# Denominators of a cross-attention kernel: first and last key tile added into the run sums on GpSimd

## The chip, the cores and the metric

One Trainium2 chip, all 8 cores. Every core runs the same program on its own half of one batch entry's queries. No core talks to another. The metric is the device time in microseconds of the slowest core.

## What is computed

Grouped-query cross attention with low-rank additions on each projection, in float32: 4 batch entries, 512 queries and 1601 keys each, width 1024, 32 query heads that share 8 key/value heads of width 32.

```python
def _lora_linear(x, W, A, B):
    return x @ W + SCALING * (x @ A @ B)
q = _lora_linear(hidden_states, Wq, Aq, Bq).reshape(bsz, q_len, NH, HD)
k = _lora_linear(traces, Wk, Ak, Bk).reshape(bsz, t_len, NKV, HD)
v = _lora_linear(traces, Wv, Av, Bv).reshape(bsz, t_len, NKV, HD)
...
scores = jnp.einsum('bhqd,bhtd->bhqt', q, k) / jnp.sqrt(jnp.asarray(HD, q.dtype))
attn = jax.nn.softmax(scores, axis=-1)
context = jnp.einsum('bhqt,bhtd->bhqd', attn, v)
...
out = _lora_linear(context, Wo, Ao, Bo)
return hidden_states + out
```

What matters here is the softmax: the exponentials of the scores are multiplied with the values (the context), and their sum over all 1601 keys (the denominator) divides the context.

## The kernel before

**Stages.** A core has 256 queries. First it forms the queries, then keys and values (up to about 125 us), then it goes through the 8 key/value heads one after the other (n = 0 to 7, some 23 to 25 us each), and at last it forms the output product. In the last two heads, parts of the output product (`o_product`, L1007) fill the gaps of TensorE in place of the next head's first scores.

**One head.** 4 query heads x 256 queries give 1024 columns. The keys lie in 13 tiles of 128 (t = 0 to 12); `KEY_ORDER` puts the short one, of 65 keys, at t = 0. A head has 13 slots, one per tile. In each slot TensorE (PE) writes two halves of 512 scores (`second_scores`, L960) into one of three PSUM banks, and ScalarE (ACT) turns them into exponentials, `probs[:, t, :]` (`exp`, L596). In the same slots PE writes the first scores of a later head (`first_scores`, L947, 128 pairs in all, 16 a head and three of the slots with two), of which VectorE (DVE) takes the maximum (`read_pair`, L714).

**Contexts and denominators.** Both accumulate in one PSUM bank. The context of a tile is four 128x256 float32 products with the values (`context_tile`, L974), for the four query heads, on four strips of 32 columns of the array. A denominator block is the same four products with a matrix of ones (`denominators`, L988). The profile counts two MATMUL records for each float32 product, so a tile or a block is "x8". They don't run slot by slot but in batches behind slots 5, 8, 10, 13 and 16, where slots 13 and 16 are slots 0 and 3 of the next head (`CONTEXTS`, `BLOCKS`, `batch`).

**Run sums.** A block per tile would be 13 blocks. So GpSimd (POOL) adds tiles of `probs` into three run sums of 128x1024, and one block serves each run: `RUNS` = (1, 2, 5, 8), (3, 4, 6, 9), (7, 10, 11). Tiles 0 and 12 are in no run and have blocks of their own, which makes 5 blocks a head. The first add of a run is of two `probs` tiles, the others add to `run_sum`. Adds of tiles 5, 6, 8 and 9 (`BY_DMA`) are not computed by POOL: it only issues an accumulating DMA of 512 KB (L449), which must wait until the earlier one of the same run has landed. `ADD_ORDER` is POOL's program order over the others: tiles 2, 4, 5, 6, 8, 9, 10, 11. Between them stand `divide` (L456, behind tile 5) and `attn_low` (L460, behind tile 9) of the head before.

**Waits.** POOL's first add of run j waits until PE has read the run sum of the head before (`denom_done`). PE's block waits until the last tile of its run is in (`summed`). ACT's `copy_context` in slot 3 waits until all blocks of the head before are done. `exp(n, t)` waits until context and sum of the head before have read the same `probs` tile. `attn_low` waits for `attn_high`, which ACT does behind `exp` of slot 9.

```python
CONTEXTS = {5: (0, 1, 2), 8: (3, 4, 5, 6), 10: (7, 8), NT: (9, 10, 11), NT + 3: (12,)}
BLOCKS = {10: ((None, 0),), NT: ((0, None),), NT + 3: ((None, 12), (1, None), (2, None))}
```

SyncE's queue loads the stacks of head n + 3 (`q_stack`, `k_stack`, six loads, about 1 MB) once slot 12 of head n < 5 has its scores.

Of the kernel before, what the change touches and what calls it, by code (L numbers as in the profile page):

```python
# [8 lines left out]
ALU = mybir.AluOpType  # L9
# [4 lines left out]
NH, NKV, R = 32, 8, 16  # L14
# [18 lines left out]
NT = -(-T // P)  # L33
# [41 lines left out]
SUMMED = {t for r in RUNS for t in r}  # L75


def added_up_to(tile):

    run = next(j for j, r in enumerate(RUNS) if tile in r)  # L80
    tile = max(tile, RUNS[run][1])
    if tile in BY_DMA:
        return "moved", run, 16 * (1 + sum(t in BY_DMA for r, t in ADD_ORDER[:ADD_ORDER.index((run, tile))] if r == run))
    return "added", run, 1 + sum(t not in BY_DMA for _, t in ADD_ORDER[:ADD_ORDER.index((run, tile))])
# [5 lines left out]
BLOCK_ORDER = [block for at in sorted(BLOCKS) for block in BLOCKS[at]]  # L90
RUN_BLOCK = {run: i for i, (run, _) in enumerate(BLOCK_ORDER) if run is not None}
SINGLE_BLOCK = {tile: i for i, (_, tile) in enumerate(BLOCK_ORDER) if tile is not None}
NB = len(BLOCK_ORDER)
assert [t for at in sorted(CONTEXTS) for t in CONTEXTS[at]] == list(range(NT))
assert sorted([*SUMMED, *SINGLES]) == list(range(NT)) and sorted(SINGLE_BLOCK) == sorted(SINGLES)
assert sorted(RUN_BLOCK) == list(range(len(RUNS)))
# [3 lines left out]
DIVIDE_BEHIND, LOW_BEHIND = 5, 9  # L100
# [51 lines left out]
def rows_of(t):  # L152
    return P if t < NT - 1 else TL


def build(nc, xT, x, ctxT, wkv_in, fold_a_in, fold_b_in, wq, aq, bq, wo, ao, bo, out):
# [11 lines left out]
    with ExitStack() as ctx:  # L168
# [123 lines left out]
        def summed(n, tile):  # L292

            how, run, count = added_up_to(tile)
# [115 lines left out]
        def _(pool):  # L410
# [405 lines left out]
        def _(pe):  # L816
# [162 lines left out]
            def denominators(n, block):  # L979
                run, tile = block  # L980
# [126 lines left out]
```

## Time and profile before

| | |
|---|---|
| median of the runs | 330.95 us (lowest 330.34) |
| the profiled execution's own time | 330.52 us |
| its span, slowest core (core 4) | 328.7 us |
| spans of the eight cores | 327.0 to 328.7 us |
| PE busy | 313.7 us (95%) |
| DVE / ACT / POOL busy | 204.7 / 189.8 / 134.6 us |
| granted TensorE clock, per core | 0.995 to 1.000 |

The span runs from the first to the last instruction; the execution's time is 1.8 us longer. Busy PE is not PE at its peak, since matmuls are pipelined and each record is longer than the time it takes from its neighbours: a batch is therefore read by the chain of work, which gives each group of matmuls only the time by which it moves the end. Times in rows are microseconds from the span's start, those of one instruction in a grouped row nanoseconds.

### The profile page before, as it was taken

What the parts mean: (1) busy time and instruction counts of PE and PEld (TensorE: products, weight loads), DVE (VectorE), ACT (ScalarE), POOL (GpSimd) and SP (SyncE); (2) the same over time, 40 slices, a digit from 0 to 9 for tenths busy, and PEclk for the clock granted to TensorE, in tenths of its full rate; (3) what the DMA queues carried; (4) which work ended last, traced back from release to release, by engine and by line L of the source; (5) the groups of instructions that cost most, each with busy time, mean ns of one, the idle gap of its engine ahead of it and who ended that gap; (6) DMA issues with size and microseconds to landing.
All of it is one profiled execution on the core that took longest, in us unless ns stands there. A gap on an engine that the chain in (4) does not pass through costs nothing.

```text
span 328.7 us, 6047 instructions; the slowest of 8 cores (327.0 to 328.7 us)
## 1 busy us (share of the span) xinstructions
PE 313.7 (95%) x2404; PEld 231.2 (70%) x2404; DVE 204.7 (62%) x274; ACT 189.8 (58%) x368; POOL 134.6 (41%) x105
## 2 busy tenths in 40 slices
PE   3999979999999899999999999999999999999995
PEld 2899858999999777665665665666656555666674
DVE  2467796423839997767776676768767675540063
ACT  4464564542822038666776876857856777865610
POOL 2000310210410113575477387466466745746610
PEclk9999999999999999999999999999999999999999
DMA  6999626899475000593891991973995806936734
GB/s 151 307 271 321 198 65 163 289 228 262 162 151 140 0 0 2 109 191 83 158 195 28 174 204 37 191 158 64 177 240 124 162 0 128 198 126 115 143 100 158
DMA packets 22635, 49.07 MB, mean 149 GB/s; under 512 B 2768, under 2 KB 12496, under 8 KB 22608
## 3 DMA queue, kind: packets, MB, share of 16 engines
q1 hardware_dynamic: 18000, 31.92, 34.9%
q0 software_dynamic: 4608, 16.78, 27.7%
q8 instruction: 19, 0.31, 0.4%
q14 instruction: 8, 0.07, 0.1%
HBM read 23.82 MB, written 3.15 MB: 82 GB/s over the span
## 4 chain that ended last, share of the span: by engine, by line
PE 83%; ACT 4%; DVE 4%; DMA 4%; SPq 3%; issue 1%; ACTq 0%
PE first L947 17%; PE bank L960 15%; PE bank L974 15%; PE first L1007 7%; PE first L820 7%; PE bank L988 5%; PE bank L850 4%; PE bank L860 3%; PE first L860 3%; SPq L365 2%; DMA wq_raw<-in_wq 2%; DMA wo_raw_early<-in_wo 2%; ACT probs L596 2%; PE first L850 2%; PE bank L862 2%; PE first L862 1%
## 5 line engine op out<-in xcount | busy, mean ns | idle before, releaser
L714 DVE TENSOR_REDUCE part_max<-first 128x1 f32<-128x804 f32 x128 | 121.7, 987 | 34.0 <-PE first L947 32.6
L596 ACT ACTIVATE probs<-bank 128x512 f32<-128x512 f32 (+1 forms) x208 | 110.2, 599 | 45.8 <-PE bank L960 35.5
L947 PE MATMUL first<-k_stack,q_stack 96*128 96x402 f32 x256 | 74.0, 370 | 1.1 <-DVE part_max L714 0.9
L960 PE MATMUL bank<-q_stack,k_stack 128*128 128x512 f32 (+1 forms) x208 | 72.4, 412 | 2.3 <-ACT probs L596 2.3
L451 POOL TENSOR_TENSOR run_sum<-probs 128x1024 f32<-128x1024 f32 x24 | 59.6, 2485 | 32.9 <-ACT probs L596 32.9
L947 PEld LDWEIGHTS first<-k_stack,q_stack 96*128 96x128 f32 x256 | 42.1, 189 | 27.3 <-DVE part_max L714 15.7
L974 PE MATMUL bank<-probs,values 128*32 128x256 f32 (+1 forms) x832 | 53.2, 384 | 0.0
L960 PEld LDWEIGHTS bank<-q_stack,k_stack 128*128 128x128 f32 (+1 forms) x208 | 38.0, 185 | 15.8 <-ACT probs L596 10.9
L449 POOL DMA_DIRECT2D run_sum<-probs x32 | 27.7, 867 | 40.8 <-DMA run_sum<-probs 30.8
L974 PEld LDWEIGHTS bank<-probs,values 128*32 128x32 f32 (+1 forms) x832 | 23.0, 109 | 23.2 <-ACT probs L596 8.3
L418 POOL TENSOR_TENSOR values<-v_parts 128x256 f32<-128x256 f32 (+1 forms) x13 | 9.6, 743 | 64.0 <-ACT v_parts L535 64.0
L820 PE MATMUL first<-x_parts,chunk 128*128 128x256 f32 x192 | 28.8, 315 | 6.2 <-ACT chunk L484 5.4
L820 PEld LDWEIGHTS first<-x_parts,chunk 128*128 128x128 f32 x192 | 27.6, 221 | 7.1 <-DVE x_parts L651 4.2
L850 PE MATMUL bank<-chunk,wkv 128*128 128x384 f32 (+2 forms) x168 | 28.0, 318 | 1.9 <-DVE chunk L685 1.6
L850 PEld LDWEIGHTS bank<-chunk,wkv 128*128 128x128 f32 x168 | 25.3, 188 | 4.0 <-DVE wkv L696 3.8
L685 DVE TENSOR_TENSOR chunk<-ctx_raw,chunk 128x256 fp32r<-128x256 f32 (+2 forms) x36 | 15.8, 502 | 18.3 <-ACT chunk L515 18.3
L860 PE MATMUL bank<-wkv,chunk 128*128 128x512 f32 (+1 forms) x64 | 23.6, 396 | 0.0
L451 POOL TENSOR_TENSOR run_sum<-run_sum,probs 128x1024 f32<-128x1024 f32 x8 | 19.8, 2480 | 1.1
L425 POOL TENSOR_TENSOR chunk<-ctx_raw,chunk 128x384 fp32r<-128x384 f32 x4 | 4.1, 1016 | 35.9 <-ACT chunk L515 35.9
L862 PE MATMUL bank<-wkv,chunk 128*128 128x256 f32 (+1 forms) x64 | 17.9, 280 | 0.0
L646 DVE TENSOR_TENSOR chunk<-wq_raw,chunk 128x1024 fp32r<-128x1024 f32 (+2 forms) x10 | 10.1, 1012 | 10.6 <-ACT chunk L487 7.4
L515 ACT ACTIVATE chunk<-ctx_raw 128x384 fp32r<-128x384 f32 (+2 forms) x40 | 15.8, 460 | 1.5 <-DMA ctx_raw<-in_ctxT 1.5
(85 smaller groups left out, 330.7 us busy)
## 6 DMA issues: line engine op xcount, KB each, us to landing
run_sum<-probs POOLq DMA_DIRECT2D x32, 512.0 KB, 5.6
k_stack<-keys SPq DMA_DIRECT2D x24, 201.0 KB, 4.2
wq_raw<-in_wq SPq DMA_DIRECT2D x7, 512.0 KB, 7.5
ctx_raw<-in_ctxT SPq DMA_DIRECT2D x16, 192.0 KB, 7.3
q_stack<-q_scr SPq DMA_DIRECT2D x24, 128.0 KB, 4.4
wo_raw<-in_wo SPq DMA_DIRECT2D x5, 512.0 KB, 6.0
wq_raw<-in_wkv SPq DMA_DIRECT2D x8, 256.0 KB, 8.5
ctx_raw<-in_ctxT SPq DMA_DIRECT2D x16, 128.0 KB, 2.7
```

Of the source, the lines that this page charges most:

```text
L449: nc.gpsimd.dma_start(run_sum[:, j, :], probs[:, tile, :], accum_op=ALU.add).then_inc(moved[j], 16)
L451: nc.gpsimd.tensor_tensor(run_sum[:, j, :], probs[:, run[0], :] if i == 1 else run_sum[:, j, :], probs[:, tile, :], ALU.add).then_inc(adde ...
L596: nc.scalar.activation(probs[0:rows, t, h * BANK:(h + 1) * BANK], second[j % NSB][0:rows, :], ACT.Exp, scale=SCALE).then_inc(exp_done, 1)
L714: nc.vector.tensor_reduce(part_max[:, u, half:half + 1], first[:, 2 * half:2 * half + 2, 0:CH], AX.XY, ALU.max).then_inc(first_read, 1)
L820: last = nc.tensor.matmul(q_bank[m // 2][:, m % 2 * QN:(m % 2 + 1) * QN], wq_parts[:, k % WQ_PARTS, wp, m * P:(m + 1) * P], x_parts[:, k, ...
L850: last = nc.tensor.matmul(bank[K_BANKS[c][m]][:, 0:n], wkv[:, k, wp, m * P:(m + 1) * P], x[:, xp, k, 0:n], start=k == 0 and i == 0, stop=k ...
L860: nc.tensor.matmul(target[0:rows, :], x[:, 0, k, t0:t0 + rows], wkv[:, k, :, KV:2 * KV], start=k == 0, stop=k == KT - 1)
L862: last = nc.tensor.matmul(target[0:rows, 0:KV], x[:, 1, k, t0:t0 + rows], wkv[:, k, 0, KV:2 * KV], start=False, stop=k == KT - 1, skip_gro ...
L947: last = nc.tensor.matmul(first[:, c, 0:CH], q_stack[n % NS][0:S3, u * P:(u + 1) * P], k_stack[n % NS][0:S3, c * CH:(c + 1) * CH], start=T ...
L960: nc.tensor.matmul(second[j % NSB][0:rows_of(kt), :], k_stack[n % NS][:, kt * P:kt * P + rows_of(kt)], q_stack[n % NS][:, h * BANK:(h + 1) ...
L974: last = nc.tensor.matmul(context_ps[h * HD:(h + 1) * HD, :], values[0:rows, n, kt, :], probs[0:rows, t, h * QN:(h + 1) * QN], start=t == ...
L1007: nc.tensor.matmul(o_bank[u], attn_parts[:, k, xp, qt * P:(qt + 1) * P], wo_parts[k][:, wp, nn * BANK:(nn + 1) * BANK], start=k == 0 and i ...
```

## The change

Tiles 0 and 12 go into the run sums, both by a computed add on POOL: `RUNS` = (1, 2, 0, 5, 8), (3, 4, 6, 9), (7, 10, 11, 12). No DMA is added. In heads 0 to 6 three blocks are left of five, all in the batch behind slot 16: the block of run 0 ahead of the context of tile 12, the other two behind it. Context tile 6 goes from the batch behind slot 8 to that behind slot 10. POOL's order becomes 2, 0, 5, 4, 6, 8, 10, 9, 11, 12, with `divide` behind tile 6 and `attn_low` behind tile 8. The last head keeps its old runs and its five blocks (`LAST_...`), now all in the tail behind its contexts; its POOL order is 2, 4, 5, 6, 8, 10, 9, 11.

```diff
-RUNS = ((1, 2, 5, 8), (3, 4, 6, 9), (7, 10, 11))
-SINGLES = (0, 12)
+RUNS = ((1, 2, 0, 5, 8), (3, 4, 6, 9), (7, 10, 11, 12))
 BY_DMA = (5, 6, 8, 9)
-ADD_ORDER = ((0, 2), (1, 4), (0, 5), (1, 6), (0, 8), (1, 9), (2, 10), (2, 11))
+ADD_ORDER = ((0, 2), (0, 0), (0, 5), (1, 4), (1, 6), (0, 8), (2, 10), (1, 9), (2, 11), (2, 12))
...
+LAST_ALONE = (0, 12)
+LAST_RUNS = tuple(tuple(t for t in r if t not in LAST_ALONE) for r in RUNS)
+LAST_ADD_ORDER = ((0, 2), (1, 4), (0, 5), (1, 6), (0, 8), (2, 10), (1, 9), (2, 11))
+LAST_BLOCKS = ((None, 0), (None, 12), (0, None), (1, None), (2, None))
...
-CONTEXTS = {5: (0, 1, 2), 8: (3, 4, 5, 6), 10: (7, 8), NT: (9, 10, 11), NT + 3: (12,)}
-BLOCKS = {10: ((None, 0),), NT: ((0, None),), NT + 3: ((None, 12), (1, None), (2, None))}
+CONTEXTS = {5: (0, 1, 2), 8: (3, 4, 5), 10: (6, 7, 8), NT: (9, 10, 11), NT + 3: (12,)}
+BLOCKS = {NT + 3: (0, 1, 2)}
...
-DIVIDE_BEHIND, LOW_BEHIND = 5, 9
+DIVIDE_BEHIND, LOW_BEHIND = 6, 8
...
                 if i == 1 and n >= 1:
-                    pool.wait_ge(denom_done, (n - 1) * NB + RUN_BLOCK[j] + 1)
+                    pool.wait_ge(denom_done, (n - 1) * NB + BLOCK_ORDER.index(j) + 1)
...
-                    if t in SUMMED:
-                        act.wait_ge(*summed(n - 1, t))
-                    else:
-                        act.wait_ge(denom_done, (n - 1) * NB + SINGLE_BLOCK[t] + 1)
+                    act.wait_ge(*summed(n - 1, t))
...
             def batch(n, at):
+                for run in BLOCKS.get(at, ())[:1]:
+                    denominators(n, run)
                 for t in CONTEXTS.get(at, ()):
                     context_tile(n, t)
-                for which in BLOCKS.get(at, ()):
-                    denominators(n, which)
+                for run in BLOCKS.get(at, ())[1:]:
+                    denominators(n, run, stop=run == BLOCK_ORDER[-1])
...
-            for which in BLOCKS[NT + 3][:-1]:
-                denominators(NKV - 1, which)
+            for run, tile in LAST_BLOCKS[:-1]:
+                denominators(NKV - 1, run, tile)
             for u in range(UN):
                 o_product(u, O_TILES)
-            denominators(NKV - 1, BLOCKS[NT + 3][-1])
+            denominators(NKV - 1, *LAST_BLOCKS[-1], stop=True)
```

**POOL, one middle head.** Program order on GpSimd of before, from the add of tile 2 on (tiles 2 and 4; 5; divide; 6, 8, 9; attn_low; 10; 11):

```order
L451 TENSOR_TENSOR run_sum<-probs 128x1024 x2
L449 DMA run_sum<-probs 128x1024
L456 TENSOR_TENSOR attn<-context 128x256
L449 DMA run_sum<-probs 128x1024 x3
L460 TENSOR_TENSOR attn_parts<-attn,attn_parts 128x256
L451 TENSOR_TENSOR run_sum<-probs 128x1024
L451 TENSOR_TENSOR run_sum<-run_sum,probs 128x1024
```

The same head in the changed kernel (tiles 2; 0; 5; 4; 6; divide; 8; attn_low; 10; 9; 11 and 12):

```order
L456 TENSOR_TENSOR run_sum<-probs 128x1024
L456 TENSOR_TENSOR run_sum<-run_sum,probs 65x1024
L453 DMA run_sum<-probs 128x1024
L456 TENSOR_TENSOR run_sum<-probs 128x1024
L453 DMA run_sum<-probs 128x1024
L461 TENSOR_TENSOR attn<-context 128x256
L453 DMA run_sum<-probs 128x1024
L465 TENSOR_TENSOR attn_parts<-attn,attn_parts 128x256
L456 TENSOR_TENSOR run_sum<-probs 128x1024
L453 DMA run_sum<-probs 128x1024
L456 TENSOR_TENSOR run_sum<-run_sum,probs 128x1024 x2
```

Two adds are new, and the DMA of tile 9 has moved from ahead of `attn_low` to behind the add of tile 10.

**PE, from the batch behind slot 13 to that behind slot 16.** Program order on TensorE of before; the batch behind slot 13 is the first two rows, that behind slot 16 the last three:

```order
L974 MATMUL bank<-probs,values 32x256 x12
L988 MATMUL bank<-run_sum,ones 32x256 x4
L947 MATMUL first<-k_stack,q_stack 128x402 x2
L960 MATMUL bank<-q_stack,k_stack 128x512 x2
L947 MATMUL first<-k_stack,q_stack 128x402 x2
L960 MATMUL bank<-q_stack,k_stack 128x512
L947 MATMUL first<-k_stack,q_stack 128x402 x2
L960 MATMUL bank<-q_stack,k_stack 128x512 x3
L947 MATMUL first<-k_stack,q_stack 128x402 x2
L974 MATMUL bank<-probs,values 32x256 x4
L988 MATMUL bank<-probs,ones 32x256 x4
L988 MATMUL bank<-run_sum,ones 32x256 x8
```

And in the changed kernel:

```order
L976 MATMUL bank<-probs,values 32x256 x12
L949 MATMUL first<-k_stack,q_stack 128x402 x2
L962 MATMUL bank<-q_stack,k_stack 128x512 x2
L949 MATMUL first<-k_stack,q_stack 128x402 x2
L962 MATMUL bank<-q_stack,k_stack 128x512
L949 MATMUL first<-k_stack,q_stack 128x402 x2
L962 MATMUL bank<-q_stack,k_stack 128x512 x3
L949 MATMUL first<-k_stack,q_stack 128x402 x2
L989 MATMUL bank<-run_sum,ones 32x256 x4
L976 MATMUL bank<-probs,values 32x256 x4
L989 MATMUL bank<-run_sum,ones 32x256 x8
```

One block is gone from the batch behind slot 13; the batch behind slot 16 has the same 16 products, and its third group, the block of run 1, begins two groups into it as before.

**PE, the tail.** Program order of before, from the last head's contexts 9 to 11 on:

```order
L974 MATMUL bank<-probs,values 32x256 x12
L988 MATMUL bank<-run_sum,ones 32x256 x4
L974 MATMUL bank<-probs,values 32x256 x4
L988 MATMUL bank<-probs,ones 32x256 x4
L988 MATMUL bank<-run_sum,ones 32x256 x4
L1007 MATMUL first<-wo_in_keys,attn_parts 128x512 x12
L988 MATMUL bank<-run_sum,ones 32x256 x4
```

And in the changed kernel:

```order
L976 MATMUL bank<-probs,values 32x256 x16
L989 MATMUL bank<-probs,ones 32x256 x8
L989 MATMUL bank<-run_sum,ones 32x256 x8
L1010 MATMUL first<-wo_in_keys,attn_parts 128x512 x12
L989 MATMUL bank<-run_sum,ones 32x256 x4
```

One more block (tile 0) stands in the tail, which came behind slot 10 before; run 1's block is still the last one ahead of the 12 products of L1007.

## Rows read from the trace of the kernel before

**Rows 1.** The page, part 1: busy time, share of the span, instructions.

```profile
PE 313.7 (95%) x2404; PEld 231.2 (70%) x2404; DVE 204.7 (62%) x274; ACT 189.8 (58%) x368; POOL 134.6 (41%) x105
```

**Rows 2.** Busy time of each engine in one period, head 4 into 5.

```profile
core 4: us, PE busy (x) PEld busy (x) DVE busy (x) ACT busy (x) POOL busy (x), PEclk, DMA share, GB/s
...
224.10:247.40 23.30, 22.96 (x207) 14.07 (x210) 16.57 (x21) 16.27 (x34) 14.45 (x11) 1.00 0.82 177
```

**Rows 3.** Chain of work, 223 to 247 us: start, us on the chain, what.

```profile
228.98 1.86 PE bank L974 x32
...
233.91 0.43 PE bank L988 x8
...
237.78 1.43 PE bank L974 x24
...
243.07 0.57 PE bank L974 x8
243.64 1.29 PE bank L988 x24
```

**Rows 4.** Timeline of ACT, head 4 into 5: start, us, instruction [idle before].

```profile
231.76 1.09 ACT L596 ACTIVATE probs<-bank 128x512 f32<-128x512 f32 x2 [1.27 <-PE bank L960]
...
233.19 1.07 ACT L596 ACTIVATE probs<-bank 128x512 f32<-128x512 f32 x2
...
240.56 3.21 ACT L596 ACTIVATE probs<-bank 128x512 f32<-128x512 f32 x6 [2.09 <-PE bank L960]
```

**Rows 5.** Timeline of DVE, the same stretch.

```profile
231.45 2.06 DVE L714 TENSOR_REDUCE part_max<-first 128x1 f32<-128x804 f32 x2 [0.91 <-PE first L947]
...
240.25 3.85 DVE L714 TENSOR_REDUCE part_max<-first 128x1 f32<-128x804 f32 x4 [1.59 <-PE first L947]
```

**Rows 6.** Timeline of POOL: first two adds of head 0, then head 4.

```profile
128.37 4.82 POOL L451 TENSOR_TENSOR run_sum<-probs 128x1024 f32<-128x1024 f32 x2 [5.33 <-ACT probs L596]
...
226.16 0.86 POOL L449 DMA_DIRECT2D run_sum<-probs  x1
226.76 1.02 POOL L456 TENSOR_TENSOR attn<-context 128x256 f32<-128x256 f32 x1
...
231.39 0.86 POOL L449 DMA_DIRECT2D run_sum<-probs  x1 [2.65 <-DMA run_sum<-probs]
235.13 0.85 POOL L449 DMA_DIRECT2D run_sum<-probs  x1 [2.88 <-DMA run_sum<-probs]
...
242.94 2.38 POOL L451 TENSOR_TENSOR run_sum<-probs 128x1024 f32<-128x1024 f32 x1 [1.34 <-ACT probs L596]
```

**Rows 7.** Timeline of POOL, the values' adds, of 128 and of 65 rows.

```profile
112.93 0.74 POOL L418 TENSOR_TENSOR values<-v_parts 128x256 f32<-128x256 f32 x1 [4.95 <-ACT v_parts L535]
...
122.31 0.73 POOL L418 TENSOR_TENSOR values<-v_parts 65x256 f32<-65x256 f32 x1 [4.37 <-ACT v_parts L535]
```

**Rows 8.** Line L449, landing of its DMAs: the issue at 226.16, then all 32.

```profile
DMA to landing us min/median/max: 4.7/4.7/4.7
...
DMA to landing us min/median/max: 4.5/5.6/6.7
```

**Rows 9.** Timeline of head 6, DVE and POOL: Wo's low parts and adds.

```profile
278.50 1.23 DVE L758 TENSOR_TENSOR wo_in_keys<-wo_raw,wo_in_keys 128x1024 fp32r<-128x1024 f32 x1 [3.26 <-ACT wo_in_keys L551]
...
285.66 3.20 POOL L451 TENSOR_TENSOR run_sum<-run_sum,probs 128x1024 f32<-128x1024 f32 x1
...
286.91 3.04 DVE L758 TENSOR_TENSOR wo_in_keys<-wo_raw,wo_in_keys 128x1024 fp32r<-128x1024 f32 x1 [0.29 <-ACT wo_in_keys L551]
```

**Rows 10.** Timeline of the last head and the tail.

```profile
304.48 0.42 ACT L609 ACTIVATE attn_parts<-attn 128x256 fp32r<-128x256 f32 x1
304.79 1.32 ACT L596 ACTIVATE probs<-bank 128x512 f32<-128x512 f32 x2
...
306.84 0.85 POOL L449 DMA_DIRECT2D run_sum<-probs  x1 [2.91 <-DMA run_sum<-probs]
...
312.66 0.61 PE L988 MATMUL bank<-run_sum,ones 128*32 128x256 f32 x8
```

More of the change, by code:

```diff
@@ L78, in added_up_to @@
-def added_up_to(tile):
-    run = next(j for j, r in enumerate(RUNS) if tile in r)
-    tile = max(tile, RUNS[run][1])
+LAST_ALONE = (0, 12)
+LAST_RUNS = tuple(tuple(t for t in r if t not in LAST_ALONE) for r in RUNS)
+LAST_ADD_ORDER = ((0, 2), (1, 4), (0, 5), (1, 6), (0, 8), (2, 10), (1, 9), (2, 11))
+LAST_BLOCKS = ((None, 0), (None, 12), (0, None), (1, None), (2, None))
+def added_up_to(tile, last):
+    runs, order = (LAST_RUNS, LAST_ADD_ORDER) if last else (RUNS, ADD_ORDER)
+    run = next(j for j, r in enumerate(runs) if tile in r)
+    if tile == runs[run][0]:
+        tile = runs[run][1]
@@ L82, in added_up_to @@
     if tile in BY_DMA:
-        return "moved", run, 16 * (1 + sum(t in BY_DMA for r, t in ADD_ORDER[:ADD_ORDER.index((run, tile))] if r == run))
-    return "added", run, 1 + sum(t not in BY_DMA for _, t in ADD_ORDER[:ADD_ORDER.index((run, tile))])
-CONTEXTS = {5: (0, 1, 2), 8: (3, 4, 5, 6), 10: (7, 8), NT: (9, 10, 11), NT + 3: (12,)}
-BLOCKS = {10: ((None, 0),), NT: ((0, None),), NT + 3: ((None, 12), (1, None), (2, None))}
+        return "moved", run, 16 * (1 + sum(t in BY_DMA for r, t in order[:order.index((run, tile))] if r == run))
@@ L89 @@
+    return "added", run, 1 + sum(t not in BY_DMA for _, t in order[:order.index((run, tile))])
+CONTEXTS = {5: (0, 1, 2), 8: (3, 4, 5), 10: (6, 7, 8), NT: (9, 10, 11), NT + 3: (12,)}
+BLOCKS = {NT + 3: (0, 1, 2)}
 BATCH_SLOTS = {at % NT for at in (*CONTEXTS, *BLOCKS)}
-BLOCK_ORDER = [block for at in sorted(BLOCKS) for block in BLOCKS[at]]
-RUN_BLOCK = {run: i for i, (run, _) in enumerate(BLOCK_ORDER) if run is not None}
-SINGLE_BLOCK = {tile: i for i, (_, tile) in enumerate(BLOCK_ORDER) if tile is not None}
+BLOCK_ORDER = [run for at in sorted(BLOCKS) for run in BLOCKS[at]]
@@ L93 @@
 NB = len(BLOCK_ORDER)
 assert [t for at in sorted(CONTEXTS) for t in CONTEXTS[at]] == list(range(NT))
[L95 to L96 removed]
+assert sorted(t for r in RUNS for t in r) == list(range(NT)) and sorted(BLOCK_ORDER) == list(range(len(RUNS)))
+assert sorted([*LAST_ALONE, *(t for r in LAST_RUNS for t in r)]) == list(range(NT))
 COPY_SLOT = 3
 RECIP_SLOTS = (4, 5, 6)
[L100 removed]
+DIVIDE_BEHIND, LOW_BEHIND = 6, 8
@@ L292, in summed @@
         def summed(n, tile):
-            how, run, count = added_up_to(tile)
+            how, run, count = added_up_to(tile, n == NKV - 1)
             if how == "moved":
@@ L440, in add_tile @@
             def add_tile(n, j, tile):
-                run = RUNS[j]
-                i = run.index(tile)
+                run = (LAST_RUNS if n == NKV - 1 else RUNS)[j]
+                i, rows = run.index(tile), rows_of(KEY_ORDER[tile])
                 if i == 1 and n >= 1:
-                    pool.wait_ge(denom_done, (n - 1) * NB + RUN_BLOCK[j] + 1)
+                    pool.wait_ge(denom_done, (n - 1) * NB + BLOCK_ORDER.index(j) + 1)
                 pool.wait_ge(exp_done, exps(n, tile))
@@ L450, in add_tile @@
                 else:
-                    nc.gpsimd.tensor_tensor(run_sum[:, j, :], probs[:, run[0], :] if i == 1 else run_sum[:, j, :],
-                                            probs[:, tile, :], ALU.add).then_inc(added, 1)
+                    so_far = probs[:, run[0], :] if i == 1 else run_sum[:, j, :]
+                    nc.gpsimd.tensor_tensor(run_sum[0:rows, j, :], so_far[0:rows], probs[0:rows, tile, :],
+                                            ALU.add).then_inc(added, 1)
             def divide(n):
@@ L463, in _ @@
             for n in range(NKV):
-                for i, (j, tile) in enumerate(ADD_ORDER):
+                for i, (j, tile) in enumerate(LAST_ADD_ORDER if n == NKV - 1 else ADD_ORDER):
                     add_tile(n, j, tile)
-                    if (n, i) == (0, 1):
+                    if (n, tile) == (0, 4):
                         add_values(NT - 1)
@@ L977, in context_tile, with denominators @@
                 last.then_inc(context_done, 1)
-            def denominators(n, block):
-                run, tile = block
+            def denominators(n, run, tile=None, stop=False):
                 if run is None:
```

7 lines of the change are left out of this document (3 added, 4 removed).

## The prediction

> **What bounds the kernel now.** I read the page first. TensorE is busy for 95% of the span, the other engines for 41 to 62% [rows 1]. Those shares don't say what one denominator block costs, so I took one head period by stretches: 23.3 us, TensorE's granted clock at its full level (2.4 GHz), PE busy 22.96 us, ACT 16.27, DVE 16.57, POOL 14.45 [rows 2]. The other heads from 0 to 5 look the same; 6 and 7, with output products in their gaps, are a little longer. The chain of work over one period runs almost wholly through PE, and in it the batches stand with what each adds to the end [rows 3]: 32 records 1.86 us, 24 records 1.43 us, so 8 records (one tile or one block) 0.43 us; the block behind slot 10 shows 0.43 us as well, and the three behind slot 16 1.29 us. The last look was at the engines that PE feeds. ACT sits idle 1.27 us behind the batch of slot 8 and 2.09 us behind that of slot 13 [rows 4], DVE 0.91 and 1.59 us [rows 5], each released by PE. So at these two places PE is what everybody waits for.
>
> **What is removed.** In heads 0 to 6 two blocks go, 14 in all: 14 x 0.43 = 6.02 us of PE work on the chain. Where they go matters. The batch behind slot 8 loses one tile (it moves to slot 10, where the block of tile 0 leaves, so that batch keeps its length). The batch behind slot 13 loses its block. Behind slot 16 the same four groups stay. Is a shorter batch worth its full length? It is as long as ACT and DVE are still idle behind it: 1.27 - 0.43 = 0.84 and 0.91 - 0.43 = 0.48 us at slot 8, 1.66 and 1.16 us at slot 13. The smallest remainder is DVE's 0.48 us, so I count all 0.86 us per head: a period of 22.4 us. In the last head slot 8 also loses a tile, and the block of tile 0 comes back in the tail; run 0's block only moves. That is nothing there in sum.
>
> **What is added on POOL.** Seven heads get two more computed adds. Two adds back to back take 4.82 us, so one is 2.41 us [rows 6]. The add of tile 0 covers 65 rows; that saves nothing, since 65 rows take 0.73 us where 128 take 0.74 [rows 7]. A DMA issue takes 0.6 us from POOL (226.16 to 226.76), `divide` 1.02, and I take the same for `attn_low` [rows 6]. POOL's work in a head becomes 6 x 2.41 + 4 x 0.6 + 2 x 1.02 = 18.9 us of 22.4. That hides behind PE only if nobody waits for it, so I put its order on the clock, in the times of head 4 before, less 0.43 us behind slot 8 and 0.86 us behind slot 13.
> - Tile 2 of the next head: its exponentials released the add at 242.94, so 242.1 now. The add must also wait for the block of run 0, which is now behind slot 16: batch at 243.07 - 0.86 = 242.2, first group 0.57 [rows 3], so 242.8, 0.7 us late. In this head's own times: 220.4.
> - Tiles 2 and 0 until 225.2, DMA 5, tile 4 until 228.2, DMA 6, `divide` until 229.8. DMA 8 needs DMA 5 landed: 225.2 + 4.7 [rows 8] + 0.5 (from that landing at 230.86 to the issue at 231.39 [rows 6, 8]) = 230.4.
> - `attn_low` waits for ACT's work behind slot 9: 231.76 + 1.09 - 0.43 + 0.42 = 232.8 [rows 4, 10], done at 233.9. The exponentials of tile 10 end at 233.19 + 1.07 - 0.43 = 233.8 [rows 4]. So POOL has caught up, with 1.8 us idle ahead of `attn_low`.
> - Tile 10 until 236.4, DMA 9, tiles 11 and 12 until 241.8; next head's first add at 242.8. Another 1.0 us idle: 2.8 us per head are left.
> - Who waits behind this? PE's block of run 2 comes at about 243.6, 1.8 us after tile 12 is in. ACT needs the sum of tile 12 only for the same slot a head later. Cost 0; with POOL's idle gone each microsecond more would be paid in every head.
>
> **DMA 9 is late next.** It was issued at 235.13 [rows 6]; behind the add of tile 10 it goes out at 236.4. Landings take 4.5 to 6.7 us, median 5.6 [rows 8], and about 0.5 until the waiter runs: 242.5, at worst 243.6. PE wants run 1 at 243.64 + 0.43 - 0.86 = 243.2. So 0 per head at the median, 0.4 at worst, 2.8 us over seven heads. I take 0, as DMA 9 now goes out 6 us behind DMA 8 and has no second transfer of its kind beside it; the stack loads that do run beside it keep me from certainty.
> In the tail: ACT's work behind slot 9 ends at 304.90 - 0.43, tile 10's exponentials at 304.79 + 1.32 - 0.43 = 305.7 [rows 10], the add at 308.3, and DMA 9 goes out then instead of at 306.84. With the lone landing of 4.5 us and 0.5: 313.3; with 6.7: 315.5. PE reaches run 1's block at 312.66 as before (slot 8 gives 0.43, tile 0's block takes it) [rows 10]. PE then stands in front of 12 output products that it could do. I take 0.6 us, nearest to the short landing, since no other big transfer runs there; the bounds are 0 and 2.8.
>
> **Sum.** 330.52 (the profiled execution's own time) - 6.0 + 0.6 = 325.1 us. The median is 0.4 us above that execution; I say 325.3.
>
> **Rivals.**
> - *Run 1's transfer holds PE* (0.14): 0.4 us in seven heads and 2.8 in the tail take back 5.6 of 6.0: up to 330, about 328 in the middle. For it: the later issue, beside 1 MB of stack loads in heads 0 to 4. Against: 0.7 us slack at the median landing.
> - *The blocks were hidden anyway* (0.07): ACT and DVE set the pace, PE only idles more: 330.5 + 0.6 = 331. Against: both wait for PE behind the two batches [rows 4, 5].
> - *POOL becomes the bound, slower* (0.04): an add beside the wrong DVE work took 3.20 us [rows 9]. Six such a head are 4.7 us more against 2.8 idle: period 24.3, seven times 1.0 over today's: 337.5. It decides from an add of 2.41 + (2.8 + 0.86) / 6 = 3.0 us. Against: the 2.41 us were taken beside DVE's maxima, which read PSUM.
> - *Collisions in head 6* (0.05): there DVE splits Wo beside the adds; such an instruction takes 1.23 us alone and took 3.04 beside an add of 3.20 [rows 9]. With tiles 11 and 12 both added late in the head, two of them can each hold POOL up by at most their 1.2 us: 241.8 + 2.4 is 0.6 us past 243.6, in one head: 325.9.
> The Trainium skill ("SBUF — State Buffer", "Who interferes with whom") says that a DVE instruction with two SBUF inputs and a GpSimd one that reads SBUF block each other for the whole instruction. By that rule it is these collisions that cost, and the heads without such DVE work lose nothing; the stretched pair in the trace agrees.
> - *Over 2%* (0.06): each batch also has about 0.14 us that is not its products (1.43 - 3 x 0.43) [rows 3], and PE waits at its ends. If 0.15 us per head of that goes too: 325.3 - 1.0 = 324.3 or just under.
> - The forecast has 0.64, with a range of its own of 324.6 to 326.3.
>
> **Numbers.** 2% of 330.95 is 6.6 us, about what a measurement of this kernel can tell from no change. Only the last rival gets to 324.3: faster 0.06. Slower needs 337.6: 0.02, the worse half of POOL as the bound. Within 2%: 0.92. The range 324.3 to 328.6 leaves out the hidden blocks, POOL as the bound, the upper part of the held PE, and the fringe below.
>
> **What would show it.** Period: 22.4 us in heads 1 to 5. Batches on the chain of 1.43 us behind slots 5, 8, 10 and 13. ACT idle near 0.8 behind slot 8 and 1.7 behind slot 13. POOL's first add of a head released by PE's block, DMA 9 behind tile 10's add with no PE wait behind slot 16, and in the tail one short wait of PE for it. The prediction is wrong if PE waits for `run_sum` in every head, if adds grow over 3 us, or if the period stays above 23.

## The result, and the profile after

| | before | changed |
|---|---|---|
| median | 330.34 us (329.76 to 330.95) | 327.07 us (326.31 to 327.43) |
| ratio | | 0.990, interval 0.987 to 0.993 |
| profiled execution, its span (core 4 in both) | 330.52, 328.7 us | 327.43, 325.6 us |
| POOL busy | 134.6 us | 167.8 us |

3.3 us faster by the ratio, 3.1 by the spans. A fourth run of the kernel before, at 363.42 us, was in the slow state of the chip and is left out. The sum had said 5.4 us. So the time is inside the range of 324.3 to 328.6 us, but outside the forecast's own 324.6 to 326.3, and over 2 us of the gain are missing.

The page, part 1, answers to [rows 1]:

```profile
PE 308.8 (95%) x2292; PEld 227.4 (70%) x2292; DVE 201.5 (62%) x274; ACT 189.6 (58%) x368; POOL 167.8 (52%) x119
```

To see where the missing time went, I cut both traces at the same instruction, the first product of the batch behind slot 5, in each head. Busy time by stretch of the changed kernel, one line for each period (window, its length, PE, PEld, DVE, ACT and POOL busy, granted clock, share of the DMA engines, GB/s):

```profile
131.02:154.19 23.17, 22.16 (x191) 13.40 (x194) 16.21 (x20) 15.81 (x33) 20.30 (x12) 1.00 0.67 135
154.19:176.57 22.38, 22.03 (x190) 13.51 (x194) 16.56 (x21) 16.23 (x34) 18.39 (x13) 1.00 0.68 141
176.57:198.95 22.38, 22.03 (x191) 13.51 (x194) 16.56 (x21) 16.23 (x34) 19.30 (x13) 1.00 0.70 140
198.95:221.31 22.36, 22.01 (x191) 13.52 (x194) 16.56 (x21) 16.22 (x34) 19.25 (x13) 1.00 0.69 141
221.31:245.01 23.70, 22.26 (x191) 13.39 (x194) 16.56 (x21) 16.23 (x34) 20.53 (x13) 1.00 0.79 175
245.01:267.38 22.37, 22.03 (x191) 13.51 (x194) 16.57 (x21) 16.22 (x34) 17.99 (x12) 1.00 0.51 96
267.38:292.75 25.37, 24.84 (x199) 15.38 (x202) 11.14 (x12) 19.07 (x37) 18.63 (x13) 1.00 0.64 146
```

And of the kernel before, its first, fifth and last period:

```profile
131.18:154.35 23.17, 22.82 (x206) 14.02 (x210) 16.21 (x20) 15.81 (x33) 13.67 (x10) 1.00 0.66 135
...
224.12:247.37 23.25, 22.91 (x206) 14.02 (x210) 16.57 (x21) 16.22 (x34) 14.40 (x11) 1.00 0.82 177
...
270.62:296.00 25.38, 25.29 (x214) 15.96 (x218) 12.95 (x12) 19.30 (x37) 15.34 (x11) 1.00 0.65 146
```

Four periods of the changed kernel have the 22.4 us of the forecast. Three don't: the first has 23.17 us as before, the fifth 23.70 where it had 23.25, the last 25.37 where it had 25.38. Against 0.86 us saved in each, that is 0.86, 1.3 and 0.85 us lost: 3.0 us. The other cores lose in the same three periods: over the eight, the first takes 22.8 to 23.4 us, the fifth 22.6 to 24.2, the last 25.1 to 25.4.

**The four good ones.** ACT and DVE behind the batches of slots 8 and 13, timeline of head 4, answer to [rows 4, 5]:

```profile
228.22 2.06 DVE L716 TENSOR_REDUCE part_max<-first 128x1 f32<-128x804 f32 x2 [0.49 <-PE first L949]
...
228.53 1.09 ACT L598 ACTIVATE probs<-bank 128x512 f32<-128x512 f32 x2 [0.84 <-PE bank L962]
...
236.58 3.86 DVE L716 TENSOR_REDUCE part_max<-first 128x1 f32<-128x804 f32 x4 [1.16 <-PE first L949]
...
236.90 3.21 ACT L598 ACTIVATE probs<-bank 128x512 f32<-128x512 f32 x6 [1.66 <-PE bank L962]
```

0.84 and 1.66 us on ACT, 0.49 and 1.16 on DVE: what was left after taking 0.43 off each. The blocks paid their full length.

**Heads 0 and 4.** The chain of work of the changed kernel in head 4 (start, us on the chain, what):

```profile
229.96 1.07 ACT probs L598 x2
231.63 1.87 issue
233.49 7.96 DMA run_sum<-probs
241.50 1.07 PE bank L989 x16
```

Its POOL timeline, answering to [rows 6]:

```profile
223.14 0.87 POOL L453 DMA_DIRECT2D run_sum<-probs  x1 [0.55 <-POOL run_sum L456]
...
228.27 1.20 POOL L453 DMA_DIRECT2D run_sum<-probs  x1
...
231.17 2.38 POOL L456 TENSOR_TENSOR run_sum<-probs 128x1024 f32<-128x1024 f32 x1 [0.30 <-ACT probs L598]
233.49 0.87 POOL L453 DMA_DIRECT2D run_sum<-probs  x1
234.10 5.22 POOL L456 TENSOR_TENSOR run_sum<-run_sum,probs 128x1024 f32<-128x1024 f32 x2
240.08 2.36 POOL L456 TENSOR_TENSOR run_sum<-probs 128x1024 f32<-128x1024 f32 x1 [0.76 <-PE bank L989]
```

The exponentials of tile 10 release the add at 231.17, DMA 9 goes out behind it at 233.49, and its landing takes 8.0 us; no landing of this core before took more than 6.7 [rows 8]. In head 0 it is 7.7 us. PE stands with the context of tile 12 done and waits for run 1. The same wait in the timeline of PE, head 0 and head 4:

```profile
150.68 1.07 PE L989 MATMUL bank<-run_sum,ones 128*32 128x256 f32 x16 [0.66 <-DMA run_sum<-probs]
...
241.50 1.07 PE L989 MATMUL bank<-run_sum,ones 128*32 128x256 f32 x16 [1.10 <-DMA run_sum<-probs]
```

POOL itself is in time: tile 12 is in at 239.3, and the next add starts at 240.08 because PE's block of run 0 releases it. In heads 1, 2, 3 and 5 DMA 9 lands after 5.5, 5.5, 5.7 and 4.5 us.

SyncE's queue says what runs beside it:

```profile
233.66 1.27 SPq L376 DMA_DIRECT2D q_stack<-q_scr  x3
234.97 3.92 SPq L369 DMA_DIRECT2D k_stack<-keys  x3
238.94 48.38 SPq L363 DMA_DIRECT2D wo_raw<-in_wo  x5
```

The stack loads start 0.2 us behind DMA 9 (they used to start 1.8 us behind it, at 236.90 against 235.13), and in head 4 two Wo loads of 512 KB follow. But that alone doesn't set these two heads apart, for in heads 1 to 3 the stack loads start as close. Head 3, timelines of POOL and SyncE, and the landing of this DMA:

```profile
211.15 0.87 POOL L453 DMA_DIRECT2D run_sum<-probs  x1
...
211.30 1.26 SPq L376 DMA_DIRECT2D q_stack<-q_scr  x3
...
DMA to landing us min/median/max: 5.7/5.7/5.7
```

What head 0 has besides is DMA 8: it goes out only 4.0 us ahead of DMA 9 (138.94 and 142.94) and lands after 6.6, so both are under way for 2.6 us. In heads 1 to 4 the distance is 6.1, 4.8, 5.2 and 5.2 us, and they overlap by 0.6 to 1.4 us. Heads 3 and 4 have the same distances to DMA 8 and to the stack loads; of the loads issued there only the Wo loads are new. Whether those make the difference is asked below.

**Head 6.** The chain there leaves PE as well:

```profile
274.17 1.07 ACT wo_in_keys L556
275.26 1.24 DVE wo_in_keys L760
276.52 6.01 DMA wo_raw<-in_wo
282.59 0.92 issue
283.51 0.58 ACT probs L598
```

Wo part 3 is split behind slot 8 (ACT, DVE), which frees a buffer, into which part 5 is loaded, which ACT must split in slot 12 before it may go on to the exponentials of head 7. From 274.17 to 283.51 these are 9.3 us of fixed length; the kernel before had the same chain (277.40 to 286.78, 9.4 us), and there it just fitted the time that PE needed.

### The profile page after: what moved, and what is told of

Read it like the earlier page. It is cut to its first block, busy times and chain, and to the rows that moved or that the text cites. A ratio compares the mean times of both kernels' runs of the same rounds, so it can differ in the third digit from the quotient of the medians.

```text
span 325.6 us, 5851 instructions; the slowest of 8 cores (321.9 to 325.6 us)
## 1 busy us (share of the span) xinstructions
PE 308.8 (95%) x2292; PEld 227.4 (70%) x2292; DVE 201.5 (62%) x274; ACT 189.6 (58%) x368; POOL 167.8 (52%) x119
## 3 DMA queue, kind: packets, MB, share of 16 engines
HBM read 23.82 MB, written 3.15 MB: 83 GB/s over the span
## 4 chain that ended last, share of the span: by engine, by line
PE 77%; DMA 9%; ACT 4%; DVE 4%; issue 3%; POOL 1%; SPq 1%; ACTq 0%; POOLq 0%; DVEq 0%
PE first L949 15%; PE bank L962 12%; PE bank L976 12%; PE bank L852 7%; PE first L822 7%; PE first L1010 6%; DMA run_sum<-probs 5%; PE bank L862 4%; PE bank L989 4%; ACT probs L598 3%; PE first L852 3%; PE first L862 3%; PE bank L864 2%; DMA wq_raw<-in_wq 2%; DMA wo_raw<-in_wo 2%
## 5 line engine op out<-in xcount | busy, mean ns | idle before, releaser
L456 POOL TENSOR_TENSOR run_sum<-run_sum,probs 128x1024 f32<-128x1024 f32 (+1 forms) x22 | 54.9, 2496 | 2.0
L976 PEld LDWEIGHTS bank<-probs,values 128*32 128x32 f32 (+1 forms) x832 | 23.7, 109 | 22.4 <-ACT probs L598 6.7
L453 POOL DMA_DIRECT2D run_sum<-probs x32 | 29.6, 924 | 11.0 <-ACT probs L598 5.4
L852 PEld LDWEIGHTS bank<-chunk,wkv 128*128 128x128 f32 x168 | 25.3, 188 | 4.1 <-DVE wkv L698 3.8
L540 ACT ACTIVATE v_parts<-bank 128x512 f32<-128x512 f32 (+1 forms) x8 | 4.8, 600 | 21.0 <-PE bank L864 21.0
```

What stands on the lines that cost most here:

```text
L456: nc.gpsimd.tensor_tensor(run_sum[0:rows, j, :], so_far[0:rows], probs[0:rows, tile, :], ALU.add).then_inc(added, 1)
L852: last = nc.tensor.matmul(bank[K_BANKS[c][m]][:, 0:n], wkv[:, k, wp, m * P:(m + 1) * P], x[:, xp, k, 0:n], start=k == 0 and i == 0, stop=k ...
L976: last = nc.tensor.matmul(context_ps[h * HD:(h + 1) * HD, :], values[0:rows, n, kt, :], probs[0:rows, t, h * QN:(h + 1) * QN], start=t == ...
```

## The experiments

Each edit is on the changed kernel unless said. They ran in three groups, each with the kernel before on the same chip: the later loads, Wo part 3 and the adds left out (331.1 us before), then the order of adds and blocks, tile 6 and the first combined run (333.5 us), then the repeats and the edits on the kernel before (333.5 us). So ratios to the kernel before are compared, and periods of core 4, which don't contain the stage ahead of the heads. There, in the first 125 us, the granted clock of core 4 was 0.94 to 0.98 in these runs, against 1.00 in the first two traces; behind it, it was 1.00 in all.

### The loads beside DMA 9

```diff
-                    sp.wait_ge(second_ready, (n + 1) * TILES)
+                    sp.wait_ge(second_ready, (n + 1) * TILES + 4)
                     sp.wait_ge(k_lo, NC * MK)
                     stack_queries(n + NS)
```

> Edit: the changed kernel, with SyncE's stack loads of head n + 3 (and with them the two Wo loads that follow in its queue behind head 4) held back from slot 12 of head n to slot 1 of head n + 1. Theory A (DMA 9 lands late because it shares with these loads, and PE waits for run 1): its landing falls from 7.7 us in head 0 and 8.0 us in head 4 to about 5, the periods that end in head 1 and head 5 fall from 23.2 and 23.7 us to 22.4, together 2.1 us off the changed kernel's 327.1, so about 325.0. Rival B (POOL's two more adds make it late): nothing changes, 327.1. Rival C (the loads are needed early): slower than 327.1, with PE waiting for q_stack or k_stack.

326.82 us, ratio 0.9865 (0.9846 to 0.9884). Busy time by stretch, heads 0 and 4 of this kernel:

```profile
132.52:154.83 22.31, 22.00 (x187) 13.49 (x186) 16.21 (x20) 15.82 (x32) 19.44 (x12) 1.00 0.67 137
221.93:244.33 22.40, 22.06 (x188) 13.51 (x187) 16.56 (x21) 16.23 (x34) 19.27 (x13) 1.00 0.70 140
```

Both lost periods are back at 22.3 and 22.4 us: 2.2 us on this core against the first trace. DMA 9 lands after 6.6 and 5.7 us there; the 6.6 in head 0 is more than the 5 that I expected, and just in time. PE of this core waits for none of the later loads.

The comparison on one chip is with the kernel of the section on head 6 below, which leaves the loads and the order of heads 0 to 5 as they are. Its head 0 on core 4:

```profile
130.38:153.63 23.25, 22.18 (x191) 13.37 (x194) 16.21 (x20) 15.81 (x33) 20.40 (x12) 1.00 0.67 135
```

Over the eight cores DMA 9 of head 0 lands there after 7.2 to 7.9 us, with the loads held back after 5.7 to 6.6; in head 4 after 6.3 to 7.8 against 5.0 to 6.0. With the loads held back all eight cores have periods of 22.3 us in head 0 and 22.4 in head 4. So it is the loads that make DMA 9 too late in both heads.

By the ratio the gain over the changed kernel is 0.35% of the time, some 1.2 us where 2.1 were expected, with intervals that overlap a little.

With only the two Wo loads held back:

```diff
+                        if j == WO_EARLY:
+                            sp.wait_ge(second_ready, (n - 1) * TILES + 8)
                         load_wo(j)
```

> Edit: the changed kernel, with only the two Wo loads (output weights, parts 3 and 4) held back from the end of head 4 to slot 3 of head 5. If these loads are what makes DMA 9 of head 4 land after 8.0 us, that one falls to 5.5 to 6 and the period falls from 23.7 to 22.4: 1.3 us less, 325.8; head 0 keeps its wait. If the stack loads alone do it, head 4 keeps its 23.7 us and the time its 327.1.

328.04 us, ratio 0.9903 (0.9881 to 0.9924): nothing in the total. In head 4:

```profile
220.48:243.30 22.82, 22.27 (x187) 13.40 (x187) 16.56 (x21) 16.23 (x33) 19.66 (x13) 1.00 0.78 175
```

22.82 us is between the two expectations: DMA 9 lands after 7.1 us here, 8.0 in the first trace. That is no proof against the Wo loads, though. Over the eight cores the landings of head 4 are 6.5 to 7.3 us, median 7.0, and in the kernel of the same chip that has the Wo loads in their old place 6.3 to 7.8, median 7.0. Only the longest are missing. So it is the stack loads that count, and why head 4 with them lands later than head 3 (5.7 to 6.1 us on seven cores here, 7.3 on one) stays open.

### Do POOL's adds cost anything?

The two new adds left out (in heads 0 to 6 the denominators lack tiles 0 and 12):

```diff
-RUNS = ((1, 2, 0, 5, 8), (3, 4, 6, 9), (7, 10, 11, 12))
+RUNS = ((1, 2, 5, 8), (3, 4, 6, 9), (7, 10, 11))
-ADD_ORDER = ((0, 2), (0, 0), (0, 5), (1, 4), (1, 6), (0, 8), (2, 10), (1, 9), (2, 11), (2, 12))
+ADD_ORDER = ((0, 2), (0, 5), (1, 4), (1, 6), (0, 8), (2, 10), (1, 9), (2, 11))
```

> Edit: the changed kernel without its two new adds: tiles 0 and 12 are in no run sum in heads 0 to 6, so the denominators lack them there. This is the gain of the 14 blocks with nothing paid on POOL. Theory A (transfers, not adds): DMA 9 still goes out behind the add of tile 10, lands as late in heads 0 and 4, and the time is that of the changed kernel, 326.5 to 327.1. Rival B (the adds cost): the time falls by the whole missing 2 to 3 us, to 324.5 to 325.

326.42 us, ratio 0.9867 (0.9838 to 0.9895). As a ratio, that is 325.9 us beside the 330.3 of the first table: between the two expectations, nearer to theory A. Its periods of heads 0, 4 and 6:

```profile
132.15:154.45 22.30, 21.98 (x187) 13.49 (x186) 16.21 (x20) 15.82 (x32) 13.81 (x9) 1.00 0.71 140
221.61:244.30 22.69, 22.24 (x188) 13.40 (x187) 16.56 (x21) 16.21 (x34) 14.48 (x10) 1.00 0.79 173
266.67:291.34 24.67, 24.53 (x195) 15.36 (x194) 9.88 (x12) 19.03 (x37) 14.90 (x11) 1.00 0.67 150
```

The other periods are the same 22.4 us with or without the adds, so their own length costs nothing there. Head 4 still waits for run 1 (0.3 us on this core, and 1.03 us on core 0 before PE's block of it). But heads 0 and 6 come out better without the adds, on all eight cores, at 22.3 and 24.7 us. Both times an issue has moved. In head 0, DMA 8 goes out 5.5 us ahead of DMA 9 instead of 4.0, since POOL comes to it 1.8 us earlier, measured from ACT's exponentials, without the add of tile 0, and DMA 9 lands after 5.5 to 7.1 us where it took 7.2 to 7.9 on the same chip with the adds. In head 6, DMA 8 goes out 3.0 us ahead of the Wo load (272.91 and 275.87) instead of 2.2 (274.30 and 276.52); on core 4 the load lands after 4.7 instead of 6.0 us and DMA 8 after 6.4 instead of 7.8, and ACT doesn't wait. So the adds do have a price there: they push DMA 8 closer to the transfer that matters. No run moves only that issue, so this reading is argued, not shown.

### Which side of the tile-10 add

DMA 9 ahead of the add of tile 10, as before the change:

```diff
-(0, 8), (2, 10), (1, 9), (2, 11), (2, 12))
+(0, 8), (1, 9), (2, 10), (2, 11), (2, 12))
```

> Edit: the changed kernel, with DMA 9 ahead of the add of tile 10 in heads 0 to 6, as in the kernel before. DMA 9 has to wait on POOL until DMA 6 has landed. Theory A with POOL's order on the clock: in head 4 DMA 9 goes out at 232.1 in place of 233.5, the adds of 10, 11 and 12 come 1.5 us later and the last ends at 240.8, while PE asks for run 2 at 240.2. So heads 0 and 4 lose their waits for run 1 and every head gains one of 0.5 to 0.8 us for run 2: periods of 22.9 to 23.2 us, 327.5 to 329. Rival (POOL has room for it, and only the late issue of DMA 9 was wrong): all periods 22.4, 325.0.

334.46 us, ratio 1.0013 (0.9996 to 1.0031): the whole gain is gone. Heads 3 and 4, and the timeline of PE at the end of head 3:

```profile
201.06:223.91 22.85, 22.22 (x187) 13.41 (x186) 16.57 (x21) 16.24 (x33) 19.37 (x13) 1.00 0.71 138
223.91:246.69 22.78, 22.24 (x187) 13.38 (x186) 16.57 (x21) 16.24 (x33) 19.32 (x13) 1.00 0.81 171
```

```profile
220.91 0.64 PE L989 MATMUL bank<-run_sum,ones 128*32 128x256 f32 x8 [0.28 <-POOL run_sum L456]
```

Now PE waits in every head from 1 to 5 for POOL's last add, and the period is 0.4 us longer than the 22.4 us of the changed kernel. Head 0 takes 23.35 us: I had expected its wait for run 1 to go, but DMA 9 still goes out 4.0 us behind DMA 8 there, lands after 7.8 us and holds PE for 0.74 us. In heads 1 to 4 the stack loads now start 1.0 us behind DMA 9, not 0.2, and yet it lands after 6.2 to 7.4 us; it goes out 2.5 to 3.9 us behind DMA 8. That speaks for the distance to DMA 8 as the second thing that counts. The size was expected at 327.5 to 329, a ratio of 0.991 to 0.996; it is worse. The slowest core, core 3, shows why: two of its periods are 23.95 and 23.82 us, and in both the landing of DMA 6, for which DMA 9 has to wait at the head of POOL's queue, takes 5.9 and 5.7 us in place of core 4's 4.7, so that DMA 9 goes out 6.4 and 6.3 us behind DMA 6 instead of 5.2, and all adds behind it come as much later. So DMA 9 stands between two things that can be late, and the changed order is the right one of the two.

### One block later

PE asks for run 1 last:

```diff
-BLOCKS = {NT + 3: (0, 1, 2)}
+BLOCKS = {NT + 3: (0, 2, 1)}
```

> Edit: the changed kernel, with the blocks behind slot 16 in the order run 0, run 2, run 1 in heads 0 to 6, so that PE asks for run 1 one block (0.43 us) later and for run 2 as much earlier. Theory A (PE waits there for the landing of DMA 9, some 0.8 us in head 0 and 1.3 us in head 4): each wait loses 0.43 us, so the periods of 23.2 and 23.7 us become 22.7 and 23.2, the others stay at 22.4, and the time is 0.9 us lower, 326.2. Rival (the sum of run 2, computed last on POOL, is the one that is late): the periods grow, above 327.1.

328.56 us, ratio 0.9858 (0.9842 to 0.9873); the expected 326.2 beside 327.1 us are a ratio of 0.987. Heads 0 and 4 of core 4:

```profile
131.37:153.67 22.30, 21.95 (x188) 13.51 (x187) 16.22 (x20) 15.86 (x32) 19.45 (x12) 1.00 0.69 140
220.77:243.14 22.37, 22.02 (x188) 13.49 (x187) 16.57 (x21) 16.23 (x33) 19.27 (x13) 1.00 0.77 170
```

On this core 0.43 us were enough for both, since DMA 9 landed after 6.4 and 6.8 us here, earlier than in the first trace. On cores 0, 2 and 6 head 0 still takes 22.96, 23.16 and 23.27 us, with landings of 7.9 to 8.2. Landings differ that much from run to run, so the changed kernel ran again on this chip, beside the last kernels:

> Edit: none, the changed kernel on the chip of this study's last runs, so that it stands beside the others without the differences between chips. Expected: ratio 0.990 to the kernel before, waits of PE for run 1 in heads 0 and 4. If the waits depend on the chip, other heads show them.

330.33 us, ratio 0.9897 (0.9875 to 0.9918): the same ratio, with heads 0 and 4 of core 4 at 22.80 and 22.52 us. On core 4 the waits are in the same two heads and smaller; part of what the reordered blocks gained there isn't theirs. By the ratios, whose intervals just don't touch, they gained 0.4%. The heads that wait depend on the core: on core 5 head 2 waits as well (23.03 us, landing 7.3), and on core 6 none does.

### Where a batch is shortened

Tile 6 left behind slot 8, so that the batch of slot 10 is the shorter one:

```diff
-CONTEXTS = {5: (0, 1, 2), 8: (3, 4, 5), 10: (6, 7, 8), NT: (9, 10, 11), NT + 3: (12,)}
+CONTEXTS = {5: (0, 1, 2), 8: (3, 4, 5, 6), 10: (7, 8), NT: (9, 10, 11), NT + 3: (12,)}
```

> Edit: the changed kernel, with the context of tile 6 left in the batch behind slot 8, so that it is the batch behind slot 10 that gets shorter by 0.43 us. Theory (a shorter batch pays only where ACT or DVE idle behind it; ACT has no idle time behind slot 10, where it stacks maxima and is the pace until slot 13): the 0.43 us are lost, periods of 22.8 in place of 22.4 us in heads 1, 2, 3 and 5, the time 1.7 to 2.6 us higher, 329. Rival (PE's work counts wherever it is): 22.4 us and 327.1.

331.90 us, ratio 0.9955 (0.9940 to 0.9970). Slower than the changed kernel, and by as much as expected (329 us, a ratio of 0.996), but not for the reason that I gave: the number was luck. Heads 1 and 4:

```profile
152.82:175.28 22.46, 22.11 (x188) 13.57 (x187) 16.56 (x21) 16.10 (x34) 19.29 (x13) 1.00 0.67 141
221.66:244.80 23.14, 22.31 (x188) 13.46 (x187) 16.56 (x21) 16.09 (x34) 19.60 (x13) 1.00 0.77 171
```

Where nothing waits for run 1 (heads 1 and 5) the period is 22.46 us, not 22.8: behind slot 10, too, the shorter batch paid 0.34 of its 0.43 us, although ACT shows no idle time there. Its row of six exponentials now takes 3.01 us instead of 3.20, so there may have been short gaps inside the merged row. The loss is DMA 9: tile 10's exponentials come 0.43 us later while PE asks for run 1 at the same place of the period, and heads 2 and 4 take 23.61 and 23.14 us; PE's weight loads wait five times for run 1 in this trace, 4.0 us together, against three times and 3.1 us in the changed kernel's. So moving tile 6 bought slack for DMA 9, not a shorter head.

### Head 6

```diff
-WO_AT = {3: (6, 8), 4: (6, 10), 5: (6, 12), 6: (7, 12), 7: (7, 12)}
+WO_AT = {3: (6, 6), 4: (6, 10), 5: (6, 12), 6: (7, 12), 7: (7, 12)}
```

> Edit: the changed kernel, with the split of Wo part 3 in slot 6 of head 6 in place of slot 8. Theory (head 6 gained nothing since the split of part 3, then the load of part 5 into the same buffer, then its split in slot 12 form a chain of fixed length across the stretch that was shortened): the load starts some 3 us earlier, ACT no longer waits for it, head 6 takes 24.5 us in place of 25.4, the time is 0.9 us lower, 326.2. Rival (head 6 is bound by PE's output products): 25.4 us and 327.1 as now. Other rival (an extra 1.06 us on ACT ahead of the batch of slot 8 delays that batch): 327.1 or above.

```profile
265.41:290.19 24.78, 24.65 (x195) 15.42 (x194) 10.21 (x12) 19.29 (x37) 19.48 (x13) 1.00 0.66 149
```

24.78 us, where 24.5 were expected: 0.6 of the 0.86 us are back. All eight cores take 24.8 us; with the loads held back on the same chip, and this split in its old place, they take 25.1 to 25.3. The split in slot 12 shows no wait (timeline of ACT, changed kernel first, then this one):

```profile
282.55 1.06 ACT L556 ACTIVATE wo_in_keys<-wo_raw 128x1024 fp32r<-128x1024 f32 x1 [1.16 <-DMA wo_raw<-in_wo]
```

```profile
279.44 1.05 ACT L556 ACTIVATE wo_in_keys<-wo_raw 128x1024 fp32r<-128x1024 f32 x1
```

The total, 327.60 us, ratio 0.9895 (0.9866 to 0.9924), can't tell 0.6 us.

### Together, and on the kernel before

> Edit: the changed kernel with three edits together: stack loads held back to slot 1 of the next head, the split of Wo part 3 in slot 6 of head 6, and the block of run 1 last. If the causes are apart, their gains add: all periods of heads 0 to 5 at 22.4 us, head 6 at 24.8 or 24.5, together 2.7 us less than the changed kernel, a ratio to the kernel before of 0.982, 324.4 on the chip where that one took 330.6. If they share one transfer limit, less: the loads held back meet Wo's in head 5 or the first scores wait for their stacks, and it stays near the ratio of 0.9865 that the held-back loads alone gave.

327.88 us, ratio 0.9835 (0.9819 to 0.9850). And again beside the changed kernel:

> Edit: the changed kernel with the three edits together (stack loads held back, the split of Wo part 3 early, the block of run 1 last), again, beside the changed kernel on the same chip. Expected: 0.7% under the changed kernel, a ratio of 0.983 to the kernel before, with no wait of PE for run 1.

328.09 us, ratio 0.9842 (0.9820 to 0.9863), where the changed kernel took 330.33, 0.9897 (0.9875 to 0.9918), on the same chip: here the gain of the edits is clear of the intervals. All three lost periods, core 4:

```profile
132.79:155.07 22.28, 21.93 (x187) 13.49 (x186) 16.22 (x20) 15.80 (x32) 19.42 (x12) 1.00 0.68 138
222.18:244.54 22.36, 22.02 (x187) 13.49 (x186) 16.57 (x21) 16.21 (x33) 19.30 (x13) 1.00 0.73 152
266.93:291.69 24.76, 24.62 (x195) 15.39 (x194) 10.24 (x12) 19.28 (x37) 19.48 (x13) 1.00 0.64 149
```

Heads 0 and 4 take 22.3 and 22.4 us on all eight cores in both runs of this kernel, head 6 24.8 us but for cores 0 and 1 of this one, with 25.2. This is the fastest version: 1.6% under the kernel before, 5.3 us, close to the 5.4 that the sum had said for the change alone. Last, two of the three edits on the kernel before:

> Edit: the kernel before the change, with the stack loads held back to slot 1 of the next head and the split of Wo part 3 in slot 6 of head 6. Theory (these two only give back what the change ran into: DMA 9 of the kernel before had slack, 5.2 to 6.7 us of landing against some 8 us until PE asked for it, and its head 6 was bound by PE up to the batch behind slot 13): within 0.5 us of the kernel before, periods 23.25 us in heads 0 to 5, head 6 at 25.2 to 25.4. Rival (the two edits are gains of their own, whatever the change): 1.5 to 2.5 us faster than before.

333.86 us, ratio 1.0009 (0.9997 to 1.0021), heads 0 to 5 at 23.2 us, head 6 at 25.62. These two edits are worth nothing without the change: they give back what it ran into. Head 6 was even 0.24 us longer than in the first trace; the expected 25.2 to 25.4 was too low. That the early split is work for ACT at a worse place is a guess.

## Why the prediction was right, and where it wasn't

The time lies in the range, and most of the mechanism stood up. But the range was also drawn around the rival of a held PE, and the forecast's own 324.6 to 326.3 us was missed. Part of the miss, 0.85 us in head 6, was in no term and in no rival; that the range still covered it is luck. Of the text's own signs of being wrong one appeared, in two heads: "if the period stays above 23" (23.17 and 23.70 us), with the PE wait behind slot 16 that it had ruled out. The adds stayed near 2.4 us, and PE waited for a run sum in no other head.

- **The worth of a block** was right: 0.43 us each, two per head, 22.4 us, with ACT's and DVE's remaining idle times to within 0.01 us.
- **POOL's clock** was nearly right. In the times of the forecast DMA 9 goes out 2.6 us behind tile 10's exponentials; it did after 2.5. The first add of a head is released by PE's block of run 0; it is. The adds took 2.38 us, and block 2 found tile 12 in. DMA 8 was the part that was off: forecast 6.0 us ahead of DMA 9, it went out 5.2 ahead in head 4, since DMA 5 left POOL 0.55 us behind the end of the add before it, which the forecast had put at nothing. The rival of POOL as the bound was near: with DMA 9 on the other side of one add (the experiment above) PE waited for POOL in every head from 1 to 5.
- **"DMA 9 is late next"** named the right place and failed in size: "So 0 per head at the median, 0.4 at worst." The median held in four heads. The worst was taken from landings before (6.7 us), and it measured 7.7 and 8.0 us, a loss of 0.86 and 1.3 us against the term of 0. The reason given for the 0 failed: DMA 9 "now goes out 6 us behind DMA 8 and has no second transfer of its kind beside it". It went out 4.0 to 5.2 us behind it in heads 0 and 2 to 4, and DMA 8 took 5.6 to 6.7 us to land, so the two overlapped, most in head 0, which had not been put on the clock at all. And the change moved the issue from 1.8 to 2.9 us ahead of the stack loads to 0.2 to 0.4 us; the text weighed these loads and still used the old maximum. Holding them back took both losses away. In the rival this is the case with 0.14, in two heads instead of seven.
- **The tail** was taken at 0.6 us and cost 0.1: four blocks 1.84 us on the chain, where 4 x 0.43 is 1.72. DMA 9 landed alone after 4.5 us, and the half microsecond behind a landing, taken from POOL, was too much for PE, which in head 4 started 0.05 us behind it.
- **Head 6** failed. "The other heads ... 6 and 7 ... are a little longer" passed over it, and 0.86 us were counted there without looking at what ended its waits. The row for it was in the trace: ACT waited 0.94 us for a Wo load before its split in slot 12. A chain of fixed length beside the batches, with no slack, hides what is taken out of them.
- **The collisions in head 6** did not decide: there DVE's splits took 1.63 and 3.32 us beside the adds, 1.23 alone, and two adds 5.31 us instead of 5.22. POOL was done at 285.9, and the next add, which PE's block of run 0 releases, came at 289.04, so nobody waited for it. The Trainium skill ("SBUF — State Buffer", "Who interferes with whom") says that a DVE instruction with two SBUF inputs contends with a GpSimd instruction that reads SBUF; the trace agrees, with nearly all of the cost on DVE.

Sum with the measured terms, core 4: -6.0 + 0.86 + 1.3 + 0.85 + 0.1 = -2.9 us. The heads also began 0.16 us earlier (131.02 against 131.18), for no reason that the change gives; with it that is the 3.1 us of the spans.

## What to carry to other kernels

A saving in a loop has to be priced head by head, not times seven: look for each period's own last wait, above all in those with extra transfers. When an edit moves a transfer, ask what it will now run beside, both what starts with it and what is still under way, and don't bound its landing by landings of the old schedule. A few tenths of slack at the consumer (another order of its inputs) and a later start of loads that nobody waits for are cheap, and worth running together with such a change.

## What was unexpected of the hardware

An accumulating transfer of 512 KB within SBUF took 4.5 us alone (head 5 and the tail, core 4), 5.5 to 5.7 us with six stack loads starting 0.2 us behind it (heads 1 to 3), 7.7 with these loads and 2.6 us of another of its kind beside it (head 0), and 8.0 in head 4. The same issue differed by 1.6 us between the cores of one execution (6.9 to 8.5 us in head 4 of the changed kernel). An add of 65 rows took as long as one of 128 (2.38 us both in head 0). And a shorter batch can pay where ACT shows no idle time behind it: 0.34 of 0.43 us behind slot 10.
